# Norm sums and count moved within a unit, and the loop turn moved inside the opening of a batch

## What was changed

Three things. On TensorE, the two norm sums of a unit go from hooks 0 and 2 to hooks 1 and 3 and stand right after that hook's gram; the count stays in hook 7 but goes ahead of filter_group. On VectorE, the flag is set before the low halves of the unit, not after. On all three engines the opening of batch i+1 is appended to the end of iteration i, so that the loop turns behind it; the loops of ScalarE and TensorE run over 1 to 6, and iteration 7 is written out behind them without a further opening.

```diff
@@ ScalarE
+            def opening(i):
+                if not first(i):
+                    for c in range(SLOTS, CHUNKS):
+                        fill(i, c)
+                ll_highs(i, 0)
+                ll_highs(i, 1)
+                ll_highs(i, 2)
+
-            def iteration(i, conv, ls):
+            def iteration(i, conv, ls, more=True):
                 b = i - 1
-                if conv:
-                    if not first(i):
-                        for c in range(SLOTS, CHUNKS):
-                            fill(i, c)
-                    ll_highs(i, 0)
-                    ll_highs(i, 1)
-                    ll_highs(i, 2)
                 if ls:
                     root(gn2, gn2_var, gn2_root, b)
...
                 if ls:
                     result(b, CONV_TILES - 1)
+                if conv and more:
+                    opening(i + 1)
...
+            opening(0)
             iteration(0, True, False)
-            with act.Fori(1, B) as i:
+            with act.Fori(1, B - 1) as i:
                 iteration(i, True, True)
+            iteration(B - 1, True, True, more=False)
             iteration(B, False, True)
@@ VectorE
-            def iteration(i, conv, ls):
+            def opening(i, ls):
                 b = i - 1
                 if ls:
                     sums(b, 7)
...
                     for t in range(4):
                         image_stats(b, 1, t)
                     gn_open(gn2, bn2, bn2_done, gn2_part, b, 8)
+
+            def iteration(i, conv, ls):
+                b = i - 1
                 if conv:
                     ll_lows(i, 0)
                     ll_lows(i, 1)
...
                                 if k == 7:
+                                    set_flag(b, h)
                                     unit_lows(b, h)
-                                    set_flag(b, h)
...
+                if conv:
+                    opening(i + 1, True)
...
+            opening(0, False)
             iteration(0, True, False)
             with dve.Fori(1, B) as i:
                 iteration(i, True, True)
@@ TensorE
+            def opening(i):
+
+                b = i - 1
+                if first(i):
+                    pe.wait_ge(pads_clear, 1)
+                else:
+                    pe.wait_ge(point_kept, kept_count(b, 7))
+                pe.wait_ge(xn_done, CHUNKS * i + SLOTS)
+                ll = [conv_ps[k][:, :].rearrange("p (h w) -> p h w", w=H1) for k in range(2)]
+                low_pass(ll[0], xa[:, 2:H0 + 2, :], 0, 16, H1)
+                pe.wait_ge(xn_done, CHUNKS * i + CHUNKS)
+                if not first(i):
+                    pe.wait_ge(acc_step, acc_count(b, 7, SUMS_AT[3]))
+                low_pass(ll[1], xa[:, 2:H0 + 2, :], 16, 32, H1)
+
-            def iteration(i, conv_on, ls):
+            def iteration(i, conv_on, ls, more=True):
                 b = i - 1
                 short_ones = [None]
-                if conv_on:
...
-                    low_pass(ll[1], xa[:, 2:H0 + 2, :], 16, 32, H1)
...
                             if k < PAIRS:
                                 gram(b, j, k, short_ones[0])
+                            if k in (1, 3) and j + AHEAD < 2 * BANDS:
+                                norm_piece(b, j + AHEAD, k // 2)
+                            if k == 7 and j + AHEAD < 2 * BANDS:
+                                count_short(b, j + AHEAD, i + 2 if conv_on and j == 2 else None)
                             if k == 1:
                                 if j > 0:
                                     filter_group(b, j - 1, 3)
...
                             if k == 7:
                                 filter_group(b, j, 2)
-                            if j + AHEAD < 2 * BANDS:
-                                if k == 7:
-                                    count_short(b, j + AHEAD, i + 2 if conv_on and j == 2 else None)
-                                if k in (0, 2):
-                                    norm_piece(b, j + AHEAD, k // 2)
...
+                if conv_on and more:
+                    opening(i + 1)
...
+            opening(0)
             iteration(0, True, False)
-            with pe.Fori(1, B) as i:
+            with pe.Fori(1, B - 1) as i:
                 iteration(i, True, True)
+            iteration(B - 1, True, True, more=False)
             iteration(B, False, True)
```

## What the kernel has to compute

```python
# x: (8, 32, 128, 128) f32
def _L0_conv_ref(x, w0, w1, w2, bias):        # three levels of Haar split
    for w in (w0, w1, w2):
        ll, lh, hl, hh = haar_dwt(curr, 0.5)
        curr = ll
        y = conv2d(stack(ll, lh, hl, hh), w, pad=2)   # 128 -> 128 channels, 5x5
        ...
    # inverse Haar from the deepest level up
    return next_ll + bias

def _L1_conv_ref(x, spatial_weight):          # 5x5 neighbours
    patches = _extract_patches(x)
    dot = einsum('bchw,bckhw->bkhw', x, patches)
    norm_x, norm_p = sqrt(sum(x * x, 1)), sqrt(sum(patches * patches, 1))
    sim = dot / maximum(norm_x * norm_p, 1e-8)
    weight = (sim + 1.0) * 0.5 * spatial_weight
    return einsum('bckhw,bkhw->bchw', patches, weight)

x = x + _L0_conv_ref(_gn(x), w0, w1, w2, bias)   # _gn: group norm, 32 groups
x = x + _L1_conv_ref(_gn(x), spatial_weight)
```

## Where the time went without the edit

| | before |
|---|---|
| median of 3 runs | 2016.01 us (1999.98 to 2024.81) |
| the profiled execution | 2011.4 us, span 2009.7 us |
| PE busy | 1638.6 us (82%) |
| DVE busy | 1370.1 us (68%) |
| ACT busy | 748.9 us (37%) |
| POOL busy | 428.0 us (21%) |
| mean granted clock of TensorE | 0.908 |
| chain that ended last | PE 56%, DVE 21%, issue 14%, ACT 4% |

### Profiler output for the unedited kernel

One profiled execution on the slowest core, in us unless ns is written; L12 is line 12 of the kernel. 1 busy time (PEld: TensorE's weight loads), 2 busy tenths in 40 slices (PEclk: granted clock), 3 DMA queues, 4 the chain that ended last, 5 costly groups with the idle time before them and its releaser, 6 DMA issues.

```text
span 2009.7 us, 52625 instructions
## 1 busy us (share of the span) xinstructions
PE 1638.6 (82%) x19071; PEld 899.9 (45%) x19071; DVE 1370.1 (68%) x1995; ACT 748.9 (37%) x1318; POOL 428.0 (21%) x760
## 2 busy tenths in 40 slices
PE   4868688888888888888888888888888889886587
PEld 3533244444544454444544454444544444443355
DVE  6434956885588756885588656884589666885554
ACT  1321134432444244432544234432444244432551
POOL 2344232212040222212040222212040222210000
PEclk8889889889998999889999889999999998898567
DMA  5233137754475627754575627754575637662665
GB/s 182 84 97 98 52 93 202 199 152 119 131 212 155 155 83 204 195 157 115 133 209 150 154 74 204 201 155 119 134 204 156 154 96 197 188 162 68 163 170 133
DMA packets 108623, 296.77 MB, mean 148 GB/s; under 512 B 24180, under 2 KB 57972, under 8 KB 107764
## 3 DMA queue, kind: packets, MB, share of 16 engines
q1 hardware_dynamic: 71408, 190.49, 36.1%
q0 software_dynamic: 36864, 101.47, 17.5%
HBM read 221.92 MB, written 69.94 MB: 145 GB/s over the span
## 4 chain that ended last, share of the span: by engine, by line
PE 56%; DVE 21%; issue 14%; ACT 4%; DVEq 2%; DMA 1%; POOL 1%; ACTq 0%; SPq 0%; POOLq 0%
PE conv L1272 14%; PE conv L1246 10%; PE gram L1337 7%; PE out_ps L1373 5%; PE stat_ps L1295 5%; PE conv L1231 5%; DVE wgt L1014 3%; PE out_ps L1362 3%; PE vals_ps L1320 3%; DVE st_s L965 2%; DVE eo L830 2%; DVE st_a L962 2%; PE conv L1493 2%; DVE st_v L976 1%; DVE st_b L957 1%
## 5 line engine op out<-in xcount | busy, mean ns | idle before, releaser
L1272 PE MATMUL conv<-thl,wconv 128*128 128x496 f16 (+2 forms) x1920 | 521.7, 398 | 29.5 <-issue 14.9
L1014 DVE SCALAR_TENSOR_TENSOR wgt<-gram,tapw 124x512 f32<-124x512 f32 x512 | 349.7, 685 | 269.0 <-PE gram L1337 232.8
L452 POOL DMA_DIRECT2D ring<-in_x x576 | 331.9, 582 | 354.2 <-ACT xa L524 263.9
L1337 PE MATMUL gram<-unit_mem 128*60 128x128 f16 x4096 | 251.5, 246 | 63.9 <-DVE wgt L1014 32.6
L1337 PEld LDWEIGHTS gram<-unit_mem 128*60 128x60 f16 x4096 | 151.2, 112 | 290.6 <-issue 289.8
L1246 PE MATMUL conv<-thl,wconv 128*128 128x480 f16 (+7 forms) x1200 | 257.7, 369 | 0.0
L1272 PEld LDWEIGHTS conv<-thl,wconv 128*128 128x128 f16 x1920 | 163.6, 101 | 197.8 <-issue 42.0
L481 POOL DMA_DIRECT2D up<-d_z x128 | 69.3, 546 | 666.1 <-DVE xa L945 630.6
L1295 PE MATMUL stat_ps<-st_sq,sq_c 128*128 128x306 f32 x256 | 112.2, 525 | 111.6 <-DVE flag L995 68.9
L524 ACT ACTIVATE vals<-vals_ps 124x512 f32<-124x512 f32 x128 | 76.2, 595 | 308.1 <-PE vals_ps L1320 307.5
L524 ACT ACTIVATE thl<-tw 128x1024 f16<-128x1024 f32 x64 | 67.7, 1058 | 329.1 <-DVE tw L830 184.2
(11 more groups left out here) (140 smaller groups left out, 2114.0 us busy)
## 6 DMA issues: line engine op xcount, KB each, us to landing
unit_mem<-d_hl SPq DMA_DIRECT2D x128, 360.0 KB
unit_mem<-d_hl SPq DMA_DIRECT2D x256, 180.0 KB
ring<-in_x POOLq DMA_DIRECT2D x288, 128.0 KB, 2.7
ring<-in_x POOLq DMA_DIRECT2D x288, 127.0 KB, 2.7
d_hl<-st_hl SPq DMA_DIRECT2D x64, 360.0 KB
d_v<-st_v SPq DMA_DIRECT2D x64, 360.0 KB
unit_mem<-d_v SPq DMA_DIRECT2D x64, 360.0 KB
up<-d_z POOLq DMA_DIRECT2D x160, 128.0 KB, 2.6
```

The source lines that it names most:

```text
L452: pool.dma_start(dst, src).then_inc(raw_in[slot], 16)
L1014: V.scalar_tensor_tensor(out=dst, in0=g, scalar=SIM_SCALE ** 2, in1=tapw[:, :].unsqueeze(1).to_broadcast([KN, 2, 2 * QN]), op0=ALU.add, op ...
L1272: last = mm(dst[:, :, b0:b1], wconv0[:, w, 2 * (p % ROWS4) + s, dx + 2, :], thl[:, p % 2, d, s, :, b0 + dx:b1 + dx] if p % ROWS4 != 1 else ...
L1337: last = mm(bank[row:row + KQ, col:col + QN], key[:, q, e_at, TH * KW * g:TH * KW * g + KQ], tile[:, :, TH * g + 1:TH * g + 1 + TH, 1:1 + ...
```

## Measured

Run time went down by 3.1%.

| | before | after |
|---|---|---|
| median | 2020.41 us (4 runs, 1999.98 to 2024.87) | 1952.38 us (4 runs, 1948.80 to 1958.81) |
| ratio | | 0.9686, 95% interval 0.9610 to 0.9761 |
| span of the profiled execution | 2009.7 us | 1957.2 us |
| mean granted clock of TensorE | 0.908 | 0.915 |

The kernel became 3.1% faster. Executions of one kernel scatter together with the granted clock: of 20 further ones of the kernel before, the fastest took 1997.70 us at 0.916 and the slowest 2025.11 us at 0.890.

A forecast was written before the change was run, and what follows sets the result against it. The prediction took TensorE to set the batch loop's pace, with VectorE close behind in the units. From 2016 us, minus 28 (flag wait), plus 3 (later second sum), minus 3 (turns), it forecast 1988 us, range 1950 to 2022.

The forecast's parts named there:

- The flag wait goes: First norm sum of each unit on TensorE: most of its 68.9 us wait for VectorE's flag vanishes, shortening the kernel about 28 us.
- The later second sum costs 3 us in the last batch: Last batch, without a convolution: VectorE's norm refinement waits on the second norm sum, one hook later; may give back 3 us.
- The turns give 3 us net: Batch openings: about 2 us hidden per batch on TensorE, ScalarE's turn takes about as much back; net gain 3 us.
- The rival, VectorE becoming the limit, at 2030 us: Every batch: ScalarE's turn and the later second sum delay VectorE's preparation; about 2030 us, no chance of its own given.

## Review

### Why the prediction was right in its direction and too small in its size

The forecast was 1988 us, faster by 28 us, with a range of 1950 to 2022. Measured were 1952.38 us, 68 us less by the medians of the same session and about 60 us less than the later runs of the kernel before. That is 2.4 us inside the range's lower end, and "faster by over 2%" had been given a chance of 0.28 only.

**Main cause.** The larger part is the norm sums' place. In hook 0, the first sum stood between TensorE and the rest of the unit until VectorE had written the previous flag: 68.9 us of idle time in 39 places. With the two sums moved alone that wait was 5.9 us and the kernel took 1973.26 us against 2013.72 (ratio 0.9814); with all moves within the unit it took 1975.45 us (0.9818). The smaller part is the loop turns. With only them moved the kernel took 1999.34 us (0.9918), 14 us less; on top of the unit's moves they gave 23 us by the medians (1975.45 to 1952.38 us) and 17 us between the two profiled executions.

**The flag wait goes: right.** The forecast was that most of the 68.9 us would vanish and that under half, 28 us, would shorten the kernel, because the next gram needs VectorE's weights. All of it vanished. Outside the openings and the last stretch, TensorE's idle time over the seven batches fell by 23 us (180.1 to 157.0 us). So the mechanism and its size held. The waits of the grams for weights grew from 32.6 to 53.5 us, and VectorE's busy share rose from 88% to 92% in one unit. The same stretches lost another 10.6 us of TensorE's busy time (1248.4 to 1237.8 us) for the same matmuls, that is, at a higher granted clock. The forecast has no such term. That the change caused it is not shown, as this time was 1229.9 to 1259.6 us across all eight kernels.

**The later second sum costs 3 us in the last batch: wrong.** With the sums alone moved, the last stretch took 165.0 us against 167.4 before. It took 172.3 us in the changed kernel, but TensorE's idle time there was 55.5 us, against 57.3 before. What grew is the busy time of the same matmuls, at a lower mean clock (length, then PE, PEld, DVE, ACT, POOL busy, clock, DMA; before, then after):

```profile
1837.05:2004.40 167.35, 110.02 (x1887) 72.63 (x1879) 90.65 (x145) 66.94 (x121) 0.00 (x0) 0.65 0.54 140
1779.80:1952.10 172.30, 116.76 (x1887) 76.34 (x1879) 89.71 (x145) 67.08 (x121) 0.00 (x0) 0.61 0.53 136
```

Why the clock was lower is not settled.

**The turns give 3 us net: this is the step that failed.** The prediction put TensorE's gain at about 2 us per batch and let ScalarE's turn, ahead of the group norm's root, take about as much back. In the profiles the seven openings shortened by 23.6 us together (openings 2 to 7 from 21.5 to 17.6 us in the mean). 10.3 us of it are idle time, about 1.5 us per opening, so the 2 us were near. Two things were missed.

First, the 13.3 us that remain are busy time: the same matmuls ran at a higher clock, and the forecast had no term for that. In one opening before, the 16 low-pass matmuls behind the turn's 4.40 us of idle time took 9.92 us at a mean granted clock of 0.80, and the eight small ones behind them 3.66 us. In the opening that answers to it they took 7.73 us at 1.00 and 2.01 us. So 3.8 us of that opening are the lower of the two clock levels, 1.2 GHz. It follows the turns: the seven openings held 89.1 and 91.8 us of busy time in the two kernels with all turns moved, and 96.2 to 103.7 us in the six others, one execution of each. The Trainium skill, "TensorE: Matmul & The Clock Gate", section "HAM oscillation — how this bites in real kernels", describes matmul loops that lose the higher clock to idle gaps between their groups. The trace agrees for the openings as a whole, but not gap by gap. Eight low-pass matmuls took 6.17 us behind 4.98 us of idle time, with only TensorE's turn moved. In the changed kernel they took 3.86 us behind 2.66 us of idle time, and in another opening 5.47 us behind 2.65 us.

Second, ScalarE's turn took next to nothing back. It made VectorE wait for the root of the group norm (before, then after):

```profile
956.24 0.27 DVE L805 TENSOR_SCALAR gn<-gn 128x1 f32<-128x1 f32 x1 [0.27 <-ACT gn L524]
933.58 0.27 DVE L810 TENSOR_SCALAR gn<-gn 128x1 f32<-128x1 f32 x1 [2.29 <-ACT gn L524]
```

Yet this delay did not reach TensorE. Its idle time in the convolutions and units was 158.2 us with the unit's moves alone and 157.0 us with the turns moved too. Without the unit's moves it was 180.1 and 179.1 us.

The turn itself is a wait of about 4 us on TensorE (3.80 us in one batch, 25.2 us over six) and about 2.6 us on VectorE (2.60 us) and ScalarE (2.63 us) that the profile puts down to no other engine. Moved behind the low-pass products, TensorE's shows as 0.77 us. The Trainium skill, "Runtime: NRT & Kernel Launch", section "Instruction fetch mechanics", says that a taken branch to code outside the pages at hand makes the engine wait for their fetch. The waits at the loop's head agree with it, but no run here shows the fetch itself.

**The rival, VectorE becoming the limit, at 2030 us: did not come.** VectorE did come closer, as said, but the batches got shorter.

### What to carry to other kernels

A side task in a busy engine's queue should stand where its input has surely arrived: here the sums one step later took 1.9% off the run time. A loop turn is idle time like any other; place it where little waits for that engine, and move the turns of all engines on the path together, because here TensorE's turn left in place, or the other two engines', took the gain away. When an idle gap on TensorE is priced, look at the busy time of the matmuls behind it too: in the openings here, busy time at the lower clock was more than half of the gain. And when two profiles are compared, compare idle and busy time apart, since the granted clock changes from one execution of the same kernel to the next (0.890 to 0.916 in 20 executions of the kernel before).

### What was not expected of the hardware

The two halves of the turn's move gave nothing alone: ratio 0.9827 with TensorE's only and 0.9818 with VectorE's and ScalarE's only, against 0.9818 with none and 0.9686 with all. An equal gap between the same two groups of eight low-pass matmuls did not give an equal clock. Behind 2.65 to 2.66 us of idle time the 16 matmuls took 7.73 us in four openings of the changed kernel and 9.34 us in two. The seven openings lost more busy time (13.3 us) than idle time (10.3 us).
